# Layer 0's attention with scores on four groups of 32 rows, rows normalised ahead of the keys, and the butterflies, folded keys and last values begun later

## The edit

- Layer 0's scores: four products of 32 rows and 154 columns, one for each head and group of rows, instead of two of 64 rows and 308 columns. The four results lie in four PSUM banks, so there is one score buffer instead of two. The zeros in the keys, the masks that made them and half of the stored keys go.
- In a slot the scores of the unit two ahead come behind `turn`, not ahead of it.
- The keys are drained with one instruction on each engine instead of two.
- x is loaded ahead of everything else, and ScalarE and VectorE normalise the first rows ahead of the key drains.
- The last values go to slot 1 of block 0, the four pieces of the folded keys to slots 2, 4, 6 and 8.
- GpSimd waits for the value weights and for both halves of the query weights before it begins the butterflies.
- Layer 1 keeps its form.

```diff
-PAIR = (2, 1)
+ROWS = (4, 2)
+LATER_FOLD = (2, 4, 6, 8)
...
+    def later(b, k):
+        if layer or b:
+            return []
+        return [("v", 0, v_at(2, 0))] if k == 1 else [("fold", 0, LATER_FOLD.index(k))] if k in LATER_FOLD else []
+
     def fills(b, k):
         usual = [(kind, b + off, i) for kind, off, i in FILLS[layer].get(k, []) if 0 <= b + off < BLOCKS]
-        return usual + first_fills(b, k) + phase_fills(b, k)
+        return usual + later(b, k) + first_fills(b, k) + phase_fills(b, k)
...
-    late = values(2) + ([] if layer else [("fold", 0, c) for c in range(DC)])
+    late = values(2) if layer else []
...
-        kz = sb("kz", [P, FT, PAIR[layer], CTX])
+        kz = sb("kz", [P, FT, CTX])
...
-        score = [ps(f"score{i}", [P, 2, 512]) for i in range(2)]
-        head_at = lambda j: (j // 2, j % 2) if layer == 0 else (j % 2, j // 2)
+        R, SETS = ROWS[layer], 4 // ROWS[layer]
+        score = [ps(f"score{i}", [P, R, 512]) for i in range(SETS)]
+        head_at = lambda j: (j % R, j // R)
...
+                if not layer:
+                    sp.dma_start(xin[:, :, :], rows_of(x_in[0])).then_inc(z["x_loaded"], 16)
                 for c in range(DC):
                     sp.dma_start(ctx_k[:, c, :, :], a["ctxT"][:, c * P:(c + 1) * P, :].rearrange("b p s -> p b s")).then_inc(z["ctx_loaded"], 16)
...
-                sp.dma_start(xin[:, :, :], rows_of(x_in[0])).then_inc(z["x_loaded"], 16)
+                if layer:
+                    sp.dma_start(xin[:, :, :], rows_of(x_in[0])).then_inc(z["x_loaded"], 16)
...
-                    if u >= 2:
-                        pe.wait_ge(z["exp_done"], (u - 1) * GH)
+                    if u >= SETS:
+                        pe.wait_ge(z["exp_done"], (u - SETS + 1) * GH)
                     for f in range(g * CG, (g + 1) * CG):
-                        for r in range(2):
-                            rows, spot = slice(64 * r, 64 * (r + 1)), f % CG
-                            last = pe.matmul(score[u % 2][:, r, spot * CTX:(spot + PAIR[layer]) * CTX],
-                                             qT[rows, f, t * P:(t + 1) * P], kz[rows, f, :, :], start=True, stop=True)
+                        for r in range(R):
+                            rows, spot = slice(dk * r, dk * (r + 1)), f % CG
+                            last = pe.matmul(score[u % SETS][:, r, spot * CTX:(spot + 1) * CTX],
+                                             qT[rows, f, t * P:(t + 1) * P], kz[rows, f, :], start=True, stop=True)
...
-                        if u + 2 < ALL:
+                        if u + 2 < ALL and layer:
                             scores(u + 2)
                         if u < ALL:
                             turn(u)
+                        if u + 2 < ALL and not layer:
+                            scores(u + 2)
...
-                for what in first[:FT]:
-                    drain(*what)
+                if layer:
+                    for what in first[:FT]:
+                        drain(*what)
                 act.wait_ge(z["eps_done"], 1)
                 deviations_of(0)
                 rows_normalised(0, range(TILES))
+                if not layer:
+                    for what in first[:FT]:
+                        drain(*what)
...
+                    pool.wait_ge(z["wv_loaded0"], 16)
+                    pool.wait_ge(z["raw1"], 16)
                     mixing_matrices(pool, a, s, z, ident, by, bw, bt)
```

More of the change, by code:

```diff
@@ L440, in attention @@
         cut = lambda room, at, n: room[:, at:at + n]
-        KZ, VM, CT = FT * PAIR[layer] * CTX, GH * GROUPS * VW, DC * BATCH * CTX
+        KZ, VM, CT = FT * CTX, GH * GROUPS * VW, DC * BATCH * CTX
         stats, mv = sb("stats", [P, TILES, 6]), sb("mv", [P, TILES, 2])
@@ L486, in attention @@
             bk, bv = sb("bk", [P, FT]), shared["bv"]
-            half_mask, half_bias = sb("half_mask", [P, 2]), sb("half_bias", [P, FT, 2])
             keyz, fold = shared["keyz"], sb("fold", [P, 2, DC, D], F32R)
@@ L503, in attention @@
         ctx_r = ctx_r.rearrange("p (c s) -> p c s", c=DC)
-        kz_next = kz_next.rearrange("p (f j k) -> p f j k", f=FT, j=PAIR[layer])
+        kz_next = kz_next.rearrange("p (f k) -> p f k", f=FT)
         vm, vr = [t.rearrange("p (j g v) -> p j g v", j=GH, g=GROUPS) for t in vm], vr.rearrange("p (j g v) -> p j g v", j=GH, g=GROUPS)
@@ L587, in load_k @@
                     src = s["kz"][layer].rearrange("p (f n) -> p f n", f=FT)
-                    sp.dma_start(kz[:, f, :, :].rearrange("p f j k -> p f (j k)"), src[:, f, :]).then_inc(z[f"k_again{g}"], 16)
+                    sp.dma_start(kz[:, f, :], src[:, f, :]).then_inc(z[f"k_again{g}"], 16)
                 def load_v(g):
@@ L596, in _ @@
                 sp.wait_ge(z["k_done"], FT)
-                sp.dma_start(s["kz"][layer], kz_next.rearrange("p f j k -> p (f j k)")).then_inc(z["kept"], 16)
+                sp.dma_start(s["kz"][layer], kz_next.rearrange("p f k -> p (f k)")).then_inc(z["kept"], 16)
                 sp.wait_ge(z["v_done"], 3 * HALVES)
@@ L982, in drain @@
                         act.wait_ge(z["k"], i + 1)
[L983 to L988, removed]
+                        if layer:
+                            act.copy(kz[:, i, :], bank[:, 0:CTX]).then_inc(z["k_first"], 1)
+                        else:
+                            act.wait_ge(z["bk_loaded"], 16)
+                            act.activation(kz[:, i, :], bank[:, 0:CTX], ACT.Identity, bias=bk[:, i:i + 1]).then_inc(z["k_first"], 1)
                     elif kind == "v":
@@ L1029, in exponential @@
                         r, spot = head_at(j)
-                        act.activation(probs[u % 3][:, j, :], score[u % 2][:, r, spot * CTX:(spot + 1) * CTX], ACT.Exp,
-                                       bias=mx[:, u % 2, 2 * r + spot:2 * r + spot + 1]).then_inc(z["exp_done"], 1)
+                        act.activation(probs[u % 3][:, j, :], score[u % SETS][:, r, spot * CTX:(spot + 1) * CTX], ACT.Exp,
+                                       bias=mx[:, u % 2, r * (GH // R) + spot:r * (GH // R) + spot + 1]).then_inc(z["exp_done"], 1)
                 def copy_turned(u):
@@ L1101, in _ @@
                 dve.memset(v[:, :, :, :], 0.0).then_inc(z["v_zeroed"], 1)
[L1102 to L1109, removed]
                 def rows_statistics(b, tiles):
@@ L1147, in drain @@
                         dve.wait_ge(z["k_first"], i + 1)
[L1148 to L1153, removed]
+                        out, src = kz_next[:, i, :], bank[:, CTX:2 * CTX]
+                        if layer:
+                            last = dve.tensor_copy(out, src)
+                        else:
+                            dve.wait_ge(z["bk_loaded"], 16)
+                            last = dve.tensor_scalar(out, src, bk[:, i:i + 1], None, ALU.add)
                         last.then_inc(z["k_done"], 1)
@@ L1223, in top @@
                     dve.wait_ge(z["scored"], u + 1)
-                    sc = score[u % 2][:, :, 0:2 * CTX].rearrange("p r (q k) -> p r q k", q=2)
-                    dve.tensor_reduce(mx[:, u % 2, :].rearrange("p (r q) -> p r q", r=2), sc, AX.X, ALU.max,
+                    sc = score[u % SETS][:, :, 0:GH // R * CTX].rearrange("p r (q k) -> p r q k", q=GH // R)
+                    dve.tensor_reduce(mx[:, u % 2, :].rearrange("p (r q) -> p r q", r=R), sc, AX.X, ALU.max,
                                       negate=True).then_inc(z["top_ready"], 1)
@@ L2044, in build @@
     scratch = lambda name, shape: nc.dram_tensor("scratch_" + name, shape, F32).ap()
-    s = {"kz": [scratch(f"kz{i}", (P, HEADS * dk // P * PAIR[i] * CTX)) for i, dk in enumerate((32, 64))],
+    s = {"kz": [scratch(f"kz{i}", (P, HEADS * dk // P * CTX)) for i, dk in enumerate((32, 64))],
          "v": [scratch(f"v{i}", (CTX, GH, GROUPS, dk + 1)) for i, dk in enumerate((32, 64))],
@@ L2061, in build @@
             shared = {name: sb(early, name, [P] + shape) for name, shape in
-                      {"wq": [DC, D], "kz_next": [HEADS * 32 // P * PAIR[0] * CTX], "ctx_k": [DC * BATCH * CTX], "ctx_r": [DC * BATCH * REM],
+                      {"wq": [DC, D], "kz_next": [HEADS * 32 // P * CTX], "ctx_k": [DC * BATCH * CTX], "ctx_r": [DC * BATCH * REM],
                        "vm0": [vm], "vm1": [vm], "vr": [vm], "bv": [D], "keyz": [RH, P], "row": [D]}.items()}
```

## What the kernel has to compute

```python
def _L0_xattn_ref(queries, keys, values, w_q, b_q, w_k, b_k, w_v, b_v, w_o, b_o):
    q = _split_heads(queries @ w_q.T + b_q)
    k = _split_heads(keys @ w_k.T + b_k)
    v = _split_heads(values @ w_v.T + b_v)
    scores = jnp.einsum('bhqd,bhkd->bhqk', q, k) / jnp.sqrt(D_K)
    weights = jax.nn.softmax(scores, axis=-1)
    attn = jnp.einsum('bhqk,bhkd->bhqd', weights, v)
    return attn.transpose(0, 2, 1, 3).reshape(B, S, H * dk) @ w_o.T + b_o

x = x + _L0_xattn_ref(_layernorm(x), ctx, ctx, ...)   # 2 x 2048 rows, 512 wide
x = x + _L0_ffn_ref(_layernorm(x), ...)               # product keys: its query weights are folded with the keys
x = x + _L1_xattn_ref(_layernorm(x), ctx, ...)        # 16 heads of 64
x = x + _L1_ffn_ref(_layernorm(x), ...)               # butterflies of 11 stages, folded into W_exp and W_con
```

## Baseline

| | |
|---|---|
| median of 3 runs | 4483.93 us (4483.88 to 4491.23) |
| profiled execution, its own time | 4482.34 us |
| its span | 4480.5 us |
| TensorE busy | 4262.9 us (95%) |
| VectorE, ScalarE, GpSimd busy | 49%, 34%, 10% |
| mean granted TensorE clock | 0.976 |

### Its profile

How to read it: one execution, slowest core, us unless ns; L and a number is a source line. 1 busy time by engine, 2 the same in 40 slices (tenths; PEclk the granted TensorE clock), 3 DMA queues, 4 the chain that set the end, 5 groups by cost and what they waited for, 6 DMA issues and landing times. The chain is left out here.

```text
span 4480.5 us, 59518 instructions
## 1 busy us (share of the span) xinstructions
PE 4262.9 (95%) x21688; PEld 3456.6 (77%) x21688; DVE 2214.4 (49%) x5596; ACT 1532.2 (34%) x3172; POOL 446.0 (10%) x495
## 2 busy tenths in 40 slices
PE   6999998999999999999999998899999997999999
PEld 4767765778888888888888886577777776888887
DVE  3444463786666666666666662334444333222222
ACT  4555553242221212121221211444444442333322
POOL 8888600000000000000000000000000000000000
PEclk7999999999999999999999999899999998999999
DMA  7575735766464545545454555200110005001000
GB/s 212 153 203 141 228 122 220 252 229 234 155 206 152 202 171 194 183 155 209 152 204 145 199 179 169 97 15 29 33 46 29 20 20 216 28 28 56 28 28 38
DMA packets 189372, 602.50 MB, mean 134 GB/s; under 512 B 27960, under 2 KB 40456, under 8 KB 161084
## 3 DMA queue, kind: packets, MB, share of 16 engines
q1 hardware_dynamic: 175164, 548.75, 35.4%
q0 software_dynamic: 13952, 50.34, 4.9%
HBM read 488.85 MB, written 109.20 MB: 133 GB/s over the span
## 5 line engine op out<-in xcount | busy, mean ns | idle before, releaser
L173 PE MATMUL ff_acc<-ff_w_s,ff_hid_s 128*128 128x512 f32 x3072 | 755.3, 395 | 0.0
L173 PEld LDWEIGHTS ff_acc<-ff_w_s,ff_hid_s 128*128 128x128 f32 x3072 | 569.1, 189 | 118.7
L173 PE MATMUL ff_work<-both_xnT,ff_w_s 128*128 128x512 f32 x2304 | 565.0, 399 | 12.1 <-DVE ff_w_s L1735 12.1
L173 PE MATMUL ff_work<-ff_xnT_s,ff_w_s 128*128 128x512 f32 x2304 | 543.5, 389 | 0.9 <-issue 0.9
L173 PEld LDWEIGHTS ff_work<-both_xnT,ff_w_s 128*128 128x128 f32 x2304 | 436.3, 190 | 117.9 <-DVE ff_w_s L1735 12.6
L173 PEld LDWEIGHTS ff_work<-ff_xnT_s,ff_w_s 128*128 128x128 f32 x2304 | 432.3, 188 | 91.6 <-issue 1.7
L1745 DVE TENSOR_TENSOR ff_hid_s<-ff_hid,ff_hid_s 128x512 fp32r<-128x512 f32 x256 | 176.9, 691 | 611.8 <-ACT ff_hid_s L1657 611.5
L173 PE MATMUL ff_acc<-ff_wcon,ff_room 128*128 128x512 f32 x1536 | 368.6, 390 | 0.0
L173 PE MATMUL ff_work<-ff_room,ff_wexp 128*128 128x512 f32 x1536 | 366.4, 389 | 1.8 <-DVE ff_room L2018 1.8
L1680 ACT ACTIVATE ff_silu<-ff_work,ff_bg 128x512 f32<-128x512 f32 x128 | 88.2, 689 | 751.1 <-PE ff_work L173 751.0
L912 PE MATMUL at_mixed<-at_v,at_ptS 128*128 128x66 f32 (+5 forms) x2560 | 327.2, 276 | 18.1 <-ACT at_ptS L1044 18.1
(11 more groups left out here) (247 smaller groups left out, 5637.5 us busy)
## 6 DMA issues: line engine op xcount, KB each, us to landing
ff_w_s<-scratch_w1s SPq DMA_DIRECT2D x112, 1024.0 KB, 4.8
ff_w_s<-scratch_w2s SPq DMA_DIRECT2D x224, 512.0 KB, 3.6
ff_w_s<-scratch_w1s SPq DMA_DIRECT2D x112, 512.0 KB, 4.1
at_bw<-in_up_w POOLq DMA_DIRECT2D x44, 512.0 KB, 5.6
at_bw<-in_down_w POOLq DMA_DIRECT2D x44, 512.0 KB, 5.8
ff_xin<-scratch_x SPq DMA_DIRECT2D x16, 1024.0 KB, 6.3
scratch_w1s<-ff_w_s SPq DMA_DIRECT2D x16, 1024.0 KB, 4.9
scratch_w2s<-ff_w_s SPq DMA_DIRECT2D x32, 512.0 KB, 5.7
```

What stands on the lines that cost most here:

```text
L173: last = pe.matmul(out, lhsT(x), rhs(y), start=start and k == 0, stop=stop and k == 2)
```

## Measured

About level: a run takes 0.32% less time than it did.

| | before | after |
|---|---|---|
| median | 4483.91 us (4479.40 to 4492.04, 6 runs) | 4466.31 us (4461.31 to 4485.72, 6 runs) |
| ratio | | 0.9968, 95% interval 0.9953 to 0.9982 |
| profiled execution, its span | 4480.5 us | 4460.3 us |

The kernel is 0.32% faster, about 14 us by the ratio and 17.6 us by the medians. A gain of 32 us was forecast. In a second comparison the kernel after had a median of 4464.5 us (4461.24 to 4469.23, 7 runs), again with a ratio of 0.9968 (0.9957 to 0.9979).

What follows compares the result with a forecast made beforehand. TensorE was taken to bound layer 0's attention, up to about 750 us. Scores 28 us, less 5 us for the single buffer, plus 9 us at the start gave 32 us, so 4452 us, range 4426 to 4478.

Steps and rivals of the forecast that it cites:

- the butterflies start 20 us later but have slack before each use: GpSimd's background butterflies: a 20 us later start, with slack of tens of us before each use; no term in the sum.
- 32-row scores: Layer 0 attention scores on four row groups: a unit takes 0.45 to 0.55 us, 0.22 less; 128 units make 28 us.
- The feared case: Rival in layer 0's scores: 32-row instructions don't overlap, unit 1.0 us, single buffer adds 0.1; about 4515 us; slower 0.06.
- One score buffer: Layer 0's scores wait for the previous unit's exponentials; only units without filler work suffer; 5 us taken off.
- The new start: Kernel start: rows normalised early, one key drain, no butterfly traffic, last values and folding into the loop; net 9 us.
- The forecast of 47 us for the first scores: Start of layer 0's attention: first scores begin at about 47 us instead of 60.8 us.
- The stop of ScalarE at the output weights: Unit 2: output weights load only behind the last values, which may stop ScalarE for 5 us or more.

## Looking back

### Why the forecast was right in direction and twice too large

**The main cause.** The 512 KB loads of GpSimd, which builds the butterfly matrices in the background, came to lie beside loads that TensorE waits for. With the last 12 of them left out the kernel took 4452.8 us (ratio to before 0.9931, interval 0.9917 to 0.9946), against 4466.3 and 4464.5 us of the kernel after (0.9968 both times): they cost it 12 to 14 us by the medians. How this comes about is seen in the profiled execution. Layer 0's attention goes through 8 blocks of 16 slots (one tile and four heads each). Up to slot 11 of block 5 the change had brought it 34 us ahead of the kernel before, and then 12.6 us of this lead went in four slots. In blocks 2, 5, 6 and 7 TensorE multiplies pieces of layer 1's weights, which are loaded three pieces ahead. Before, GpSimd issued its last butterfly load at 517 us and ended at 531.5 us, and the four slots ran from 544 to 565 us. Now they begin at 510 us, and GpSimd, which starts later, loads until 535 us and ends at 549.6 us. Its 0.5 MB every 5.5 us, two loads of 1 MB of rows, the pieces and the stores of products are under way together. The pieces issued in slots 10 to 15 took 11.3 to 17.1 us to land (the three of five whose landing the trace gives), where they took 3.6 to 6.7 us before; TensorE waited 5.6 us for one and then worked 11 us at half its clock, and the four slots took 34.0 us instead of 21.4. With the last 12 butterfly loads left out the pieces landed after 3.9 to 5.8 us and the four slots took 20.6 us. With one 1 MB load of rows moved behind these slots the pieces landed after 8.0 to 8.6 us, the four slots took 21.1 us and the kernel 4457.4 us (0.9950, interval 0.9935 to 0.9965). Without the 12 loads the kernel is 29 us (medians) to 31 us (ratio) below the kernel before, near the forecast; the kernel before was not run without them.

**The step that failed** was "the butterflies start 20 us later but have slack before each use", by which their traffic stood at nothing in the sum. The slack is there: TensorE waited for no result of GpSimd, and the last one, stored at 549.6 us, is used in block 7, which begins at about 640 us. But the price of a background engine was looked for in its deadline and not in its traffic, which measured 12 to 14 us. That the attention gets shorter has the same effect as a late GpSimd: both move the reloaded pieces under the butterfly loads. With the butterflies begun at once, as before, the four slots still took 30.6 us and the kernel 4465.8 us. With the 32-row scores alone, attention came to these slots only 5.3 us earlier and GpSimd ended at 531.2 us, and nothing was lost there (20.6 us).

**No term for the clock.** The sum had none, and it is the second thing that it lacked. With the 32-row scores alone, forecast at 28 - 5 = 23 us, the kernel took 4475.2 us, 0.17% (7 us) less than before, though the four slots lost nothing. In its profiled execution it fell 7.3 us behind in block 0, where the granted clock between 80 and 120 us was 0.51 against 0.65 before; one execution of ten, with a mean granted clock of 0.977 instead of 0.971 to 0.974, took 4458 us. That the clock is what the others lost is a reading of these figures; no run held it apart from the rest.

**32-row scores, forecast 0.22 us a unit, 28 us in all.** Near for a slot: the scores take 0.47 us instead of 0.72, and an undisturbed slot is 0.20 us shorter, since the product behind them takes 0.1 us more. In the profiled execution of the kernel after, the 76 slots from the end of block 0 to slot 11 of block 5 gained 17.0 us, 0.22 us each. The feared case, four row groups that don't overlap at 1.0 us a unit, didn't come. (Its 4515 us didn't follow from its terms either: 0.28 and 0.1 us more for 128 units are 49 us, and with the 9 us of the start taken off that is about 4524 us.) The Trainium skill, in "TensorEngine Tiling (Array Packing)", section Tiling Modes, says that different tiles can load weights and multiply in parallel; the trace agrees, eight 32-row instructions pass in 0.47 us. An estimate of what they would take one after another comes from the key products: TensorE passes 20 128-row instructions of 308 columns of the same type in 5.2 us (16.4 to 21.6 us, granted clock 1.00), 0.26 us each, so eight of half the columns would take about 1.0 us.

**One score buffer, forecast a loss of 5 us.** It cost next to nothing in the loop: TensorE's waits on the exponentials at the scores sum to 0.9 us between 60 and 750 us. Ahead of that, where no other work lay between the first units, it waited 2.9 and 1.2 us. Behind the transposes, the scores mostly find the exponentials of the unit before done.

**The new start, forecast 9 us net.** It was worth more in the profiled execution: 15.6 us at the first slot, 17.2 us at the end of block 0. The forecast of 47 us for the first scores was right (47.09 us). The stop of ScalarE at the output weights came as told, at slots 2 and 3 of block 0, in ScalarE's timeline of the kernel after:

```profile
66.56 1.23 ACT L1042 ACTIVATE at_probs<-at_score,at_mx 128x154 f32<-128x154 f32 x4 [0.75 <-DVE at_mx L1232]
70.49 1.04 ACT L972 CAST at_wo_s<-at_xres 128x1024 fp32r<-128x1024 f32 x1 [2.69 <-DMA at_xres<-in_wo]
71.55 1.28 ACT L955 ACT_TABLE_LOAD   x1
72.84 0.30 ACT L955 ACTIVATE at_std<-at_mv,at_eps 128x4 f32<-128x4 f32 x1
```

ScalarE waits 2.69 us for the weights, and its copy for TensorE comes at 73.5 us; TensorE waits 4.95 and 3.10 us, slots 3 and 4 take 3.7 and 1.3 us more than before. But slots 2, 5 and 6 won back 5.1 us. How much of the new start is left behind block 0 differs from one execution to the next. Four traces are of the same program up to 470 us (the kernel after twice, the last 12 butterfly loads left out, one load of rows moved in block 5): there the granted clock between 80 and 120 us was 0.90, 0.91, 0.71 and 0.74, and the lead at the end of block 0 was 17.2, 18.1, 8.8 and 11.1 us.

**Behind the four slots.** The last 32 slots gained 0.06 us in sum, where 0.20 us each would make 6 us: slots 3 and 6 of block 6 and slot 13 of block 7 were longer by 1.6, 1.5 and 0.9 us. And the lead of 22.7 us at the end of the attention is 20.2 us at the end of the kernel. Neither was tried for itself. The lead of this execution adds up as 17.2 us at the end of block 0, 17.0 us up to slot 11 of block 5, less 12.6 us in four slots, 0.1 us up to the last slot, 1.1 us to the feed-forward network, less 2.5 us in the rest.

**What stays open.** The loss of 12.6 us in these four slots is that of one execution. In a second profile of the same kernel they lost 1.8 us, and its lead was already 10.7 us smaller than in the first at the end of block 4, before the 12 loads begin. Part went in block 2, by the same pattern with earlier butterfly loads: a wait of 2.2 us for a piece, then 18 us at about half the clock, where the first profile had a wait of 1.7 us and the full clock. Part went in block 3, where TensorE waited 3.8 us on ScalarE's copy; ScalarE had waited for a VectorE instruction of 128x4 that took 3.00 us beside two products of GpSimd. That the last 12 butterfly loads cost the kernel after 12 to 14 us is shown by the times; which slots pay for it in each execution is not, nor whether other executions of the kernel before pay a part of it as well, since only one of them was profiled.

### What to carry to other kernels

When a stage is made shorter, look at what runs beside it and is not: the background engine's traffic now lies under later slots. Ask of each transfer that TensorE waits for how many bytes are under way with it in the new place, and not only whether its source is ready. The figure to compare is its time from issue to landing with the time between its issue and its use: loaded three pieces ahead, the pieces here could take 8.6 us without a wait, and at 17.1 us one was late. And where a short wait is followed by a stretch at half the clock, count both: here 5.6 us of waiting came with 11 us at 0.50.

### What the hardware showed that was not expected

- Four row groups of 32 rows overlap in plain float32: eight instructions of 154 columns in 0.47 us, against eight 64-row instructions of 154 columns in 0.73 us (layer 1, 3002.97 to 3003.70 us) and four 64-row ones of 308 columns in 0.72 us.
- The same program loses its time in different places from one execution to the next, with nearly the same sum: 34.2 and 18.2 us of lead at slot 11 of block 5, 22.7 and 20.8 us at the end of the attention, 4462.4 and 4464.5 us.
- The granted clock of the same stretch differs between executions of the same instructions: between 80 and 120 us 0.90, 0.91, 0.71 and 0.74 in four traces of one program up to there. In the other traces it was 0.65 (kernel before), 0.51 (32-row scores alone), 0.83 (new start alone) and 0.75 (kernel after with the butterflies begun at once). The Trainium skill, in "TensorE: Matmul & The Clock Gate", Part 1, says that the throttled state is the default and activity releases it; the trace agrees as far as it goes: the 11 us at 0.50 stand right behind TensorE's wait of 5.6 us.
- One VectorE instruction, 128x4 to 128x4, takes between 0.16 and 3.00 us while GpSimd computes the butterflies, and 0.16 us in block 6, when GpSimd has ended (at 563.93 us in the kernel after, at 585.72 us in the kernel before).
